# Recurrent block, then attention: turnings one chunk later, and the first attention's projections among the last of them

### Which function is being tuned?

```python
# per core: x is (2048, 1024), 16 heads of 64
def step(S, inp):
    r_t, k_t, v_t, d_t = inp
    kv = k_t[..., :, None] * v_t[..., None, :]
    y = jnp.einsum('bhi,bhij->bhj', r_t, S + u[None, :, :, None] * kv)
    return (d_t[..., None] * S + kv, y)
_, ys = jax.lax.scan(step, S0, (rT, kT, vT, dT))
yn = (yh - mu) / jnp.sqrt(var + EPS)              # per head
yn = yn * ln_w + ln_b
return yn * g @ Wo
...
# first attention: 8 heads of 64, windows of 512 tokens
h = shift_token(x)
q, k, v = jnp.split(h @ wqkv, 3, axis=-1)
q = l2norm(q) * qs
k = l2norm(k) * ksc
q, k = rotary_xpos(q, k)
o = local_attention(q, k, v)
...
x = xn                                            # normalized input
s = recurrence(xn)
g = silu(ffn_layers(xn))                          # two layers of attention and feed-forward
out = x0 + s * g
```

### Which lines change?

Chunk c is turned in iteration c + 3 in place of c + 2, behind the state update in place of ahead of it, and the waits on the shared bank follow. ScalarE's norm of a chunk goes ahead of its copy of the state, its copy of a turned chunk ahead of the square. The loops end with iteration 15. The last chunk's norm and the last two gated outputs on VectorE, and the last three turnings and their copies, are done between the first attention's projections of window 0. For this the ones in two value buffers are set ahead of the wait for the last store, and one key buffer and two small ones change places in SBUF. The stores of the turned output are issued one load later.

```diff
--- before.py
+++ after.py
@@ -207,6 +207,7 @@
         self.st2 = [m.f(16) for _ in range(2)]
         self.yng = [m.b(C) for _ in range(2)]
         self.yt = [m.b(8 * 512) for _ in range(2)]
+        p2_end = m.off
 
 
 
@@ -223,9 +224,11 @@
                     y.of = [at[:, 4 * 2560 + b * 2048:4 * 2560 + (b + 1) * 2048] for b in range(2)]
                     vt2 = m.b(16 * 192)
                     y.rden = m.f(512)
+                    ak1 = m.b(4 * 512)
+                    assert l or m.off >= p2_end
                     y.rk8 = m.f(64)
                     y.aq = m.b(4 * 512)
-                    y.ak = [m.b(4 * 512) for _ in range(2)]
+                    y.ak = [m.b(4 * 512), ak1]
                     y.vt = [m.b(16 * 192), m.b(16 * 192), vt2]
                 elif part == "front":
                     front = m.off
@@ -911,9 +914,10 @@
         e.wait_ge(s("p2_dv"), c - 2)
         sync_chunk(e, m, s, c)
         sync_gate(e, m, s, c - 1)
-        if c % 4 == 3 and c >= 7:
-            sync_yt(e, m, s, c // 4 - 1)
+        if c % 4 == 0 and c >= 8:
+            sync_yt(e, m, s, c // 4 - 2)
     sync_gate(e, m, s, NC - 1)
+    sync_yt(e, m, s, NC // 4 - 2)
     sync_yt(e, m, s, NC // 4 - 1)
 
 
@@ -961,7 +965,7 @@
     RQ, KK = m.rqc[c % 3], m.kkc[c % 3]
     bank = m.pb[T_BANK].bitcast(BF16)
     wait_chunk_loaded(e, s, c)
-    e.wait_ge(s("p2_yt"), c - 3)
+    e.wait_ge(s("p2_yt"), c - 4)
     for j in range(8):
         i = t.transpose(bank[:, j * 128:(j + 1) * 128], KK[:, j * 128:(j + 1) * 128], m.identb)
     i.then_inc(s("p2_tm"), 1)
@@ -1009,7 +1013,7 @@
     t = e.e
     bank = m.pb[T_BANK].bitcast(BF16)
     e.wait_ge(s("p2_fin"), c + 1)
-    e.wait_ge(s("p2_kkt"), min(c + 4, NC))
+    e.wait_ge(s("p2_kkt"), min(c + 5, NC))
     e.wait_ge(s("p2_yt"), c)
     for j in range(8):
         i = t.transpose(bank[:, j * 128:(j + 1) * 128], m.yng[c % 2][:, j * 128:(j + 1) * 128], m.identb)
@@ -1023,47 +1027,54 @@
     e.wait_ge(s("p1_g"), 8 * NT)
     pe_scores2(e, m, s, 0)
     pe_update2(e, m, s, 0)
-    for c in range(NC + 2):
+    for c in range(NC):
         if c + 1 < NC:
             pe_scores2(e, m, s, c + 1)
-        if c < NC:
-            pe_out2(e, m, s, c)
-        if c >= 2:
-            pe_turn2(e, m, s, c - 2)
+        pe_out2(e, m, s, c)
         if c + 1 < NC:
             pe_update2(e, m, s, c + 1)
+        if c >= 3:
+            pe_turn2(e, m, s, c - 3)
+
+
+def act_norm2(e, m, s, p):
+    sc = e.e
+    e.wait_ge(s("p2_red"), p + 1)
+    sc.activation(m.st2[p % 2], m.st2[p % 2], AF.Ln, scale=1.0 / 64, bias=m.cc[GN_EPS]).then_inc(s("p2_rs"), 1)
+    e.wait_ge(s("p2_rs"), 2 * p + 1)
+    sc.activation(m.st2[p % 2], m.st2[p % 2], AF.Exp, scale=-0.5).then_inc(s("p2_rs"), 1)
+
+
+def act_turned2(e, m, s, p):
+    e.wait_ge(s("p2_ytm"), p + 1)
+    e.wait_ge(s(f"p2_yst{(p // 4) % 2}"), 16 * (p // 8))
+    e.e.activation(m.yt[(p // 4) % 2].rearrange("p (g t) -> p g t", g=8)[:, :, (p % 4) * 128:(p % 4 + 1) * 128],
+                   m.pb[T_BANK].bitcast(BF16).rearrange("p (g t) -> p g t", g=8), AF.Copy).then_inc(s("p2_yt"), 1)
 
 
 def act_p2(e, m, s):
     sc = e.e
     e.wait_ge(s("p2_sz"), 2)
-    for c in range(-1, NC + 2):
+    for c in range(-1, NC):
         if c + 1 < NC:
             e.wait_ge(s("p2_tm"), c + 2)
             e.wait_ge(s("p2_um"), c)
             sc.activation(m.kkt[(c + 1) % 2], m.pb[T_BANK].bitcast(BF16), AF.Copy).then_inc(s("p2_kkt"), 1)
+        if c >= 1:
+            act_norm2(e, m, s, c - 1)
         if c + 1 < NC:
             e.wait_ge(s("p2_S"), 2 * (c + 1) + 1)
             e.wait_ge(s("p2_ym"), c)
             for o in range(2):
                 sc.activation(m.Sbf[(c + 1) % 2].rearrange("p (ct o e) -> p ct o e", ct=8, o=2)[64 * o:64 * o + 64, :, o, :],
                               m.Sst[64 * o:64 * o + 64, :].rearrange("p (ct e) -> p ct e", ct=8), AF.Copy).then_inc(s("p2_sbf"), 1)
-        if 0 <= c - 1 < NC:
-            p = c - 1
-            e.wait_ge(s("p2_red"), p + 1)
-            sc.activation(m.st2[p % 2], m.st2[p % 2], AF.Ln, scale=1.0 / 64, bias=m.cc[GN_EPS]).then_inc(s("p2_rs"), 1)
-            e.wait_ge(s("p2_rs"), 2 * p + 1)
-            sc.activation(m.st2[p % 2], m.st2[p % 2], AF.Exp, scale=-0.5).then_inc(s("p2_rs"), 1)
-        if 0 <= c < NC:
+        if c >= 3:
+            act_turned2(e, m, s, c - 3)
+        if c >= 0:
             e.wait_ge(s("p2_ysb"), c + 1)
             e.wait_ge(s("p2_red"), c)
             sc.activation(m.sq2, m.ysb[c % 2], AF.Square).then_inc(s("p2_sq"), 1)
-        if c >= 2:
-            p = c - 2
-            e.wait_ge(s("p2_ytm"), p + 1)
-            e.wait_ge(s(f"p2_yst{(p // 4) % 2}"), 16 * (p // 8))
-            sc.activation(m.yt[(p // 4) % 2].rearrange("p (g t) -> p g t", g=8)[:, :, (p % 4) * 128:(p % 4 + 1) * 128],
-                          m.pb[T_BANK].bitcast(BF16).rearrange("p (g t) -> p g t", g=8), AF.Copy).then_inc(s("p2_yt"), 1)
+    act_norm2(e, m, s, NC - 1)
 
 
 def dve_masks2(e, m, s, c):
@@ -1091,6 +1102,26 @@
     return t.rearrange("p (h e) -> p h e", h=16)
 
 
+def dve_sums2(e, m, s, p):
+    e.wait_ge(s("p2_sq"), p + 1)
+    e.wait_ge(s("p2_nrm"), p - 1)
+    e.e.tensor_reduce(m.st2[p % 2], heads16(m.sq2), AX.X, ALU.add).then_inc(s("p2_red"), 1)
+
+
+def dve_norm2(e, m, s, p):
+    e.wait_ge(s("p2_rs"), 2 * p + 2)
+    e.wait_ge(s("p2_fin"), p - 1)
+    e.e.tensor_tensor(heads16(m.yn[p % 2]), heads16(m.ysb[p % 2]),
+                      m.st2[p % 2].unsqueeze(2).broadcast_to([128, 16, 64]), ALU.mult).then_inc(s("p2_nrm"), 1)
+
+
+def dve_gated2(e, m, s, p):
+    e.wait_ge(s("p2_aff"), 2 * p + 2)
+    e.wait_ge(s("p2_ytm"), p - 1)
+    e.wait_ge(s(f"p2_g{p % 3}"), 16 * (p // 3 + 1))
+    e.e.scalar_tensor_tensor(m.yng[p % 2], m.yn[p % 2], 0.5, m.gbuf[p % 3], ALU.mult, ALU.mult).then_inc(s("p2_fin"), 1)
+
+
 def dve_p2(e, m, s):
     v = e.e
     e.wait_ge(s("p1_vgm"), 16 * NT)
@@ -1100,32 +1131,21 @@
     e.wait_ge(s("consts_b"), CONSTS_B)
     e.wait_ge(s("p1_e3"), 8 * NT)
     dve_masks2(e, m, s, 0)
-    for c in range(NC + 2):
-        if 1 <= c <= NC:
-            p = c - 1
-            e.wait_ge(s("p2_sq"), p + 1)
-            e.wait_ge(s("p2_nrm"), p - 1)
-            v.tensor_reduce(m.st2[p % 2], heads16(m.sq2), AX.X, ALU.add).then_inc(s("p2_red"), 1)
+    for c in range(NC):
+        if c >= 1:
+            dve_sums2(e, m, s, c - 1)
         if c + 1 < NC:
             dve_masks2(e, m, s, c + 1)
             dve_state2(e, m, s, c)
-        if 1 <= c <= NC:
-            p = c - 1
-            e.wait_ge(s("p2_rs"), 2 * p + 2)
-            e.wait_ge(s("p2_fin"), p - 1)
-            v.tensor_tensor(heads16(m.yn[p % 2]), heads16(m.ysb[p % 2]),
-                            m.st2[p % 2].unsqueeze(2).broadcast_to([128, 16, 64]), ALU.mult).then_inc(s("p2_nrm"), 1)
-        if c < NC:
-            e.wait_ge(s("p2_ym"), c + 1)
-            e.wait_ge(s("p2_dv"), c + 1)
-            e.wait_ge(s("p2_nrm"), c - 1)
-            v.tensor_tensor(m.ysb[c % 2], m.dvv[c % 2], m.pw[1], ALU.add).then_inc(s("p2_ysb"), 1)
+        if c >= 1:
+            dve_norm2(e, m, s, c - 1)
+        e.wait_ge(s("p2_ym"), c + 1)
+        e.wait_ge(s("p2_dv"), c + 1)
+        e.wait_ge(s("p2_nrm"), c - 1)
+        v.tensor_tensor(m.ysb[c % 2], m.dvv[c % 2], m.pw[1], ALU.add).then_inc(s("p2_ysb"), 1)
         if c >= 2:
-            p = c - 2
-            e.wait_ge(s("p2_aff"), 2 * p + 2)
-            e.wait_ge(s("p2_ytm"), p - 1)
-            e.wait_ge(s(f"p2_g{p % 3}"), 16 * (p // 3 + 1))
-            v.scalar_tensor_tensor(m.yng[p % 2], m.yn[p % 2], 0.5, m.gbuf[p % 3], ALU.mult, ALU.mult).then_inc(s("p2_fin"), 1)
+            dve_gated2(e, m, s, c - 2)
+    dve_sums2(e, m, s, NC - 1)
 
 
 def pool_p2(e, m, s):
@@ -1208,6 +1228,9 @@
         lp, (wh, pw, pp) = (l, F_USES[n - 2]) if n >= 2 else (l - 1, F_USES[n - 2])
         per = 8 if wh == "o" else 4
         e.wait_ge(s(F_FREED[wh]), per * (4 * lp + pw) + pp + 1)
+    else:
+        e.wait_ge(s("p2_msk"), 4 * NC)
+        e.wait_ge(s("p2_S"), 2 * NC - 1)
     return m.pb[F_BANK + n % 2]
 
 
@@ -1231,20 +1254,28 @@
                   in_=m.d["rope"].rearrange("p (g n) -> p g n", g=4)[:, :, w * 512:(w + 1) * 512]).then_inc(s(f"a_rope{w % 2}"), 16)
 
 
+def dve_ones(e, m, s, l, r):
+    e.e.memset(m.lay[l].vt[r].rearrange("p (n k e) -> p n k e", n=16, k=3)[:, :, 1, :], 1.0).then_inc(s("a_zero"), 1)
+
+
 def dve_attn_start(e, m, s, l):
+    if l:
+        wait_ge_done(e, s, 0)
+    for r in range(2 + l):
+        dve_ones(e, m, s, l, r)
+
+
+def dve_attn_late(e, m, s):
+
     v = e.e
-    if l == 0:
-        wait_p2_done(e, s)
-        v.memset(m.xf.rearrange("p (c t) -> p c t", c=8)[:, :, 0:1], 0.0).then_inc(s("a_zero"), 1)
-        v.memset(m.onesC, 1.0 / C).then_inc(s("a_zero"), 1)
-    else:
-        wait_ge_done(e, s, 0)
-    for r in range(3):
-        v.memset(m.lay[l].vt[r].rearrange("p (n k e) -> p n k e", n=16, k=3)[:, :, 1, :], 1.0).then_inc(s("a_zero"), 1)
-
-
```

(26 more changed lines are left out.)

### What does the profiler show before the change?

How to read it: one execution, slowest core, us unless ns; L and a number is a source line. 1 busy time by engine, 2 the same in 40 slices (tenths; PEclk the granted TensorE clock), 3 DMA queues, 4 the chain that set the end, 5 groups by cost and what they waited for, 6 DMA issues and landing times.

```text
span 2426.7 us, 31481 instructions; the slowest of 8 cores (2415.8 to 2426.7 us)
## 1 busy us (share of the span) xinstructions
PE 1951.6 (80%) x10240; PEld 879.3 (36%) x10240; DVE 1117.0 (46%) x1621; ACT 851.5 (35%) x1546; POOL 379.8 (16%) x398
## 2 busy tenths in 40 slices
PE   2799899623337787678999999878885799999998
PEld 2233333322323333223444444333332344444444
DVE  6788788546654333453222223433335422222355
ACT  6224233323324677632121102367763312120122
POOL 1010110234450000552000000000044300001000
PEclk9799999855558899889999999989998899999999
DMA  9511111653310000102222225100010032224344
GB/s 223 93 40 53 44 44 51 147 107 87 88 58 12 10 1 1 27 10 35 44 35 37 44 37 93 18 10 10 1 27 1 9 61 36 38 42 78 79 148 156
DMA packets 93309, 129.41 MB, mean 53 GB/s; under 512 B 41856, under 2 KB 59392, under 8 KB 93152
## 3 DMA queue, kind: packets, MB, share of 16 engines
q0 software_dynamic: 28928, 71.05, 16.5%
q1 hardware_dynamic: 64224, 56.35, 7.7%
HBM read 156.48 MB, written 29.36 MB: 77 GB/s over the span
## 4 chain that ended last, share of the span: by engine, by line
PE 67%; DVE 11%; issue 9%; ACT 6%; DMA 3%; POOL 2%; SPq 1%; DVEq 1%; ACTq 0%; POOLq 0%
PE ps L1813 23%; PE pw L1943 9%; PE pw L1264 5%; PE pw L781 4%; PE ps L2001 3%; PE pw L805 3%; PE pw L1326 3%; PE ps L1307 2%; PE pw L2025 2%; PE ps L1312 2%; PE ps L753 2%; PE pw L1337 1%; DMA arena<-v_d 1%; POOL arena L1788 1%; DVE arena L1128 1%
## 5 line engine op out<-in xcount | busy, mean ns | idle before, releaser
L1813 PE MATMUL ps<-arena 128*128 128x512 bf16 x2816 | 620.7, 383 | 33.1 <-DVE arena L1831 33.1
L1813 PEld LDWEIGHTS ps<-arena 128*128 128x128 bf16 x2816 | 275.4, 98 | 378.0 <-issue 49.6
L1831 DVE SCALAR_TENSOR_TENSOR arena<-ps,arena 128x512 bf16<-128x512 f32 x176 | 131.5, 750 | 465.0 <-ACT arena L1824 465.0
L1824 ACT ACTIVATE arena<-ps,arena 128x512 bf16<-128x512 f32 x176 | 121.0, 687 | 522.7 <-PE ps L1813 522.6
L1943 PE MATMUL pw<-arena 128*128 128x512 bf16 x1056 | 228.2, 379 | 0.0
L1452 ACT ACTIVATE arena<-ps,arena 128x512 bf16<-128x512 f32 (+1 forms) x448 | 204.8, 525 | 30.0 <-PE ps L1312 27.9
L1591 DVE TENSOR_TENSOR arena<-pw,arena 64x512 bf16<-64x512 f32 x64 | 44.0, 688 | 235.5 <-ACT arena L1467 235.5
L1943 PEld LDWEIGHTS pw<-arena 128*128 128x128 bf16 x1056 | 103.3, 98 | 124.6
L1800 POOL DMA_DIRECT2D arena<-w1p x44 | 23.5, 536 | 709.0 <-PE ps L1813 416.6
L1264 PE MATMUL pw<-arena 128*128 128x512 bf16 x512 | 129.5, 399 | 1.2 <-DVE arena L1959 1.2
L805 PE MATMUL pw<-arena 128*128 128x512 bf16 x512 | 124.1, 391 | 6.9 <-ACT arena L717 5.4
(11 more groups left out here) (181 smaller groups left out, 2716.7 us busy)
## 6 DMA issues: line engine op xcount, KB each, us to landing
arena<-w1p POOLq DMA_DIRECT2D x44, 512.0 KB, 5.2
arena<-w2p POOLq DMA_DIRECT2D x32, 352.0 KB, 5.6
arena<-x POOLq DMA_DIRECT2D x16, 512.0 KB, 4.2
out<-arena SPq DMA_DIRECT2D x16, 512.0 KB, 2.6
arena<-x SPq DMA_DIRECT2D x3, 2048.0 KB, 20.9
arena<-wqkv POOLq DMA_DIRECT2D x2, 3072.0 KB, 25.1
kk_d<-arena SPq DMA_DIRECT2D x32, 128.0 KB, 2.1
rq_d<-arena SPq DMA_DIRECT2D x32, 128.0 KB, 2.0
```

Of the source, the lines that this page charges most:

```text
L1813: i = e.e.matmul(m.pb[2 * (n % 2) + a], y.w1[p % 4][:, k * 256 + a * 128:k * 256 + a * 128 + 128], m.xn_at(k, t * 512, 512), start=(k == 0 ...
L1824: e.e.activation(y.ggb[n % 2], m.pb[2 * (n % 2) + 1], AF.Gelu, bias=y.b1v[:, 2 * p + 1:2 * p + 2]).then_inc(s("g_gg"), 1)
L1831: e.e.scalar_tensor_tensor(y.h4[p][:, t * 512:(t + 1) * 512], m.pb[2 * (n % 2)], y.b1v[:, 2 * p:2 * p + 1], y.ggb[n % 2], ALU.add, ALU.mul ...
```

### How long did it take before?

| | |
|---|---|
| time, median of 3 runs | 2430.0 us (2429.64 to 2521.2) |
| the profiled execution | 2428.3 us, span 2426.7 us |
| spans of the 8 cores | 2415.8 to 2426.7 us |
| TensorE busy | 1951.6 us (80%) |
| VectorE busy | 1117.0 us (46%) |
| ScalarE busy | 851.5 us (35%) |
| GpSimd busy | 379.8 us (16%) |
| chain that ended last | TensorE 67%, VectorE 11%, issue 9%, ScalarE 6%, DMA 3% |

### What happened to the run time?

The kernel now needs 3.4% less time.

The changed kernel takes 2345.9 us, before 2429.8 us: a ratio of 0.9656, with a 95% interval of 0.9637 to 0.9675. That is 84 us less. VectorE's busy time in the profile is as before (1115.1 us), TensorE's 1% less (1931.1 us); the span is 2344.8 us on the slowest core, so what went is mostly waiting.

What follows compares the result with a forecast made beforehand. The prediction took the loop through gated output and turning to bound the recurrence, and VectorE's own order to bound it next. From 2430 us it took 55 for the iterations and 11 for the tail: 2364 us, between 2342 and 2392.

Steps and rivals of the forecast that it cites:

- the turning closed the loop: Recurrence: TensorE waits 9.10 of 15.24 us for the gated output before turning, copy, transposes and scores; VectorE idles meanwhile.
- VectorE's own work: Recurrence after the change: VectorE in its own order, 9.6 us plus some hand-overs, should bound an iteration next.
- the turning's place behind the state update: Recurrence: turning behind the update lets turning, copy, transposes and scores run under VectorE's operations; no size of its own.
- The iteration of 11.0 us: Recurrence: an iteration falls from 15.24 to 11.0 us, allowing for hand-overs and GpSimd slowing VectorE; 55 us in all.
- The number of iterations: Recurrence: about 13 iterations had the long wait and would each gain, giving 55 us.
- The chunk loads: Recurrence: late loads, with VectorE and GpSimd slowing each other, give about 15.5 us an iteration; with tail costs, about 2440 us.
- The stretch from the last output to the attention: Recurrence's end: projections start under the last norms, saving 11 us after a few us are given back.
- The earlier start of VectorE's work for the attention: Attention's start: VectorE's work no longer begins behind a store of 4.45 us; worth roughly 14 us.

### Why was the prediction right in its direction and near in its size, and where its sum was off?

**The cause that was measured.** The kernel became 84 us faster (2429.8 to 2345.9 us), because in each of 12 full iterations of the recurrence two waits of VectorE went, 3.1 us for the scores and 2.2 us for the norm's factors, and because the first attention no longer starts behind the recurrence's last store. The first part is 66 to 68 us by the traces, the second 14 us by a run without it (2359.8 us, one execution) and 16 to 17 us by the traces. The four combinations of the two things in the loop, each run on the chip, give the size of each (time of an iteration; time of the kernel):

| | ScalarE's norm behind its copy of the state | ScalarE's norm ahead of it |
|---|---|---|
| turned two iterations on, its copy behind the square | 15.2 us; 2430 us (the kernel before) | 12.74 and 12.85 us; 2384.5 us with the projections among the last turnings, 2397.8 us without |
| turned three iterations on, its copy ahead of the square | 12.03 us; 2377.6 us | 9.69 us; 2345.9 us (the changed kernel) |

Turning a chunk later takes 3.1 us off an iteration, ScalarE's order of norm and copy 2.3 to 2.4 us, and they add up. In VectorE's rows before they are the two idle times of an iteration, 3.1 us ahead of the masks and 2.24 us ahead of the norm. ScalarE's other reordering, the turned chunk's copy ahead of the square, goes with the later turning in all these runs, and none parts the two. An estimate from the trace of the changed kernel: the square can't begin before about 589.2 us, 1.31 us after the output's addition began (as before, where they stand at 652.55 and 653.86), so a copy behind it would begin some 2.0 us later than its 588.31. Masks could start 1.65 us after the transposes at 589.48 (as before, where they stand at 658.75 and 660.40), so at 591.1, and they start at 592.62, so 1.5 us of that are spare. About 0.5 us of the 3.1 would then belong to the copy's place.

**That the turning closed the loop** was right, and so was its way: gated output, turning, copy out of the shared bank, transposes, scores, masks. With a chunk turned later and ScalarE's norm left behind its copy, an iteration fell from 15.2 to 12.03 us. But the prediction took this loop for the only cause of VectorE's idle time. It read TensorE's wait of 9.10 us ahead of the turning and reasoned that VectorE was idle because that loop went round. TensorE's wait is one long one for all that happens on VectorE in between, and 2.24 us of it were VectorE waiting for the norm's factors from ScalarE, which lay behind the copy of the new state there though they need nothing from it. The change moved them ahead of that copy, which the prediction did not price. With this order alone put into the kernel before, it took 2397.8 us, 32 us less.

**That the forecast came so near is in part luck.** It expected VectorE's own work to bound an iteration once the turning came later. That alone would not have done it: with the factors left behind the copy an iteration took 12.03 us, over the 11.0 us forecast, and the kernel 2377.6 us, 14 us over the 2364 us. The second wait, which the prediction had not seen, and allowances that were not needed brought the time to the other side, 18 us under the forecast.

**That the turning's place behind the state update matters** the prediction left implied. It doesn't: with the chunk turned as late but ahead of the update the kernel took 2345.9 us as well.

**The iteration of 11.0 us** was the mis-sized term: it took 9.69 us. The bound was named rightly, VectorE's own work at 9.6 us, and the 1.4 us added for hand-overs and for GpSimd slowing VectorE did not come. VectorE's operations stand back to back, with one gap of 0.17 us ahead of an operation that needs its own last result, and the slowing was already in the rows of before, where the gated output takes 2.53 us as it does after. That VectorE's work is the bound was shown by a run without GpSimd's scale and shift: the gated output took 1.22 us and the iteration 8.74 us. The number of iterations was off a little the other way, 12 from masks to masks and not 13: 12 x (15.17 - 9.69) = 66 us in place of 55, where the two traces of core 1 show 68.0 us.

**The chunk loads** were named as the strongest way to a slower kernel. This was not what happened, though twice in the 12 iterations the masks started late behind a load, by 0.61 and by 1.58 us. The chain that ended last and VectorE's timeline of the changed kernel show the second:

```profile
604.99 6.78 DMA arena<-v_d
612.01 1.01 PE ps L970 x8
```
```profile
613.66 1.89 DVE L1084 TENSOR_TENSOR arena<-ps,arena 128x512 bf16<-128x512 f32 x3 [1.58 <-PE ps L978]
```

From the masks at 514.36 to those at 633.07 the 12 iterations took 118.7 us, and 12 x 9.69 = 116.3 us without the two: the loads cost 2.4 us in all. VectorE's longest wait in the recurrence lies ahead of these iterations, and the change left it: on core 1 the masks at 508.65 us before waited 20.7 us, and those at 503.71 us after 21.6 us, for scores behind a load of values that took 35.9 and 33.4 us. All this is read from the traces; no run changed the loads.

**The stretch from the last output to the attention, sized at 11 us,** was too small: from the last output to the first exponentials 15.9 and 17.0 us went on two cores, and with the last norms and turnings back inside the recurrence the kernel took 14 us more. The earlier start of VectorE's work for the attention was sized at 14 us: from the last output to the first rotation it went from 26.6 us (706.81 to 733.42) to 9.6 us (646.94 to 656.57), which is 17 us. The prediction took off a few us because the last norm and gated outputs now stand between the attention's operations, and they were not lost: from the first rotation to the first scores it is 28.7 us before and 28.9 us after, though one gated output, three turnings and three copies now stand in it. TensorE and ScalarE had room.

**The sum.** 2430 - 66 - 17 = 2347 us with the terms read from the traces (2350 us with the 14 us of the run), where 2364 us were predicted and 2345.9 us measured; the 2.4 us lost to the loads are about made up by the last iteration, which had no scores to wait for and still became 2.2 us shorter (16.1 to 13.9 us from the masks to the last output).

### What carries over to other kernels?

When the engine with the most work in a loop isn't full, list every wait in its own row of one iteration and price each. The longest wait on another engine covers several short ones, and a change that goes for one of them may be worth as much again through the other. Small operations on a helper engine that others wait for go ahead of its larger ones whenever their inputs are ready, and a step that shares a buffer with the loop's critical part can go an iteration later if its own buffers allow it; here that took some 3 us off an iteration of 15.2. A phase's last results can wait for the next phase's work, if the buffers let it begin.

### What did the runs show of the hardware?

In this kernel's traces GpSimd and VectorE block each other, for what is left of the other's operation. The gated output reads two operands of SBUF. Alone it takes 1.22 us (with GpSimd's scale and shift left out, and 1.23 us at 663.84 us, after the recurrence), beside GpSimd 2.53 us. In the timelines of the changed kernel GpSimd's operation of 2.35 us begins 0.91 us before the gated output:

```profile
589.04 2.53 DVE L1122 SCALAR_TENSOR_TENSOR arena<-arena 128x1024 bf16<-128x1024 f32 x1
```
```profile
588.13 2.35 POOL L1165 TENSOR_TENSOR arena<-arena 128x1024 f32<-128x1024 f32 x1 [2.19 <-DVE arena L1114]
590.63 3.15 POOL L1167 TENSOR_TENSOR arena<-arena 128x1024 f32<-128x1024 f32 x1
```

GpSimd's operation ends at 590.48 and the gated output at 591.57, 1.09 us later. That is about its whole time alone, so it did its work only when GpSimd was done, and the profile counts the blocked time as busy. Then GpSimd's next operation took 3.15 us in place of 2.35, as if it in turn had stood until the gated output's end (spans on GpSimd are rough). The output's addition (L1145) and the masks, which read one operand from PSUM, and the sums, which read one, kept their 1.21, 1.87 and 1.21 us beside GpSimd. The Trainium skill states this in "SBUF — State Buffer", section "Who interferes with whom": a VectorE instruction with two SBUF inputs contends with a GpSimd instruction that reads SBUF, and the later one fully blocks; one with at most one SBUF input, outside VectorE's two-port modes, does not. The traces agree in all of these rows. Its price here was 1.31 us in each iteration, of which 0.95 us came back when GpSimd's two operations were left out.
